# Four-expert mixture in a fused tower: half of the expert groups move from the gather loop to the closing stage, the inverse root moves to VectorE, own rows load from a contiguous copy, and one scan is left behind the loop

## Chip, core and metric

One NeuronCore of a Trainium2 chip runs the whole program. The metric is the device time in microseconds. Engines: PE (TensorE), DVE (VectorE), ACT (ScalarE), POOL (GpSimd), SP (SyncE, which only issues transfers here).

## The reference

A tokenizer (three convolutions with layer norms), then an attention block, and then, on 16384 nodes (128 samples b of 128 tokens t) of 64 channels each, a block that is a graph attention used as a router, followed by four experts:

```python
h = (x_flat @ W_gat).reshape(M, HEADS, NUM_EXPERTS)
a_src = (h * att_src).sum(-1); a_dst = (h * att_dst).sum(-1)
e = leaky_relu(a_src[src] + a_dst[dst], 0.2)      # 262144 edges and a loop for each node
ee = exp(e - segment_max(e, dst)[dst])
alpha = ee / (segment_sum(ee, dst)[dst] + 1e-16)
agg = segment_sum(h[src] * alpha[:, :, None], dst) + b_gat
scores = layernorm(agg, ln_gamma, ln_beta).reshape(M, HEADS, NUM_EXPERTS).mean(1)
topk_s, topk_i = top_k(scores, 2); w = softmax(topk_s)
for ei in range(4):
    g = where(topk_i == ei, w, 0).sum(-1)
    out += g[..., None] * (gelu(x @ W1[ei] + b1[ei]) @ W2[ei] + b2[ei])   # 64 -> 128 -> 64
```

The experts' outputs depend on x alone; only their weights g need the graph.

## The kernel before

The program is a row of stages, each a block of its own with a barrier at its end: the tokenizer with a sort of the edges by destination; `attention`; `graph`, a loop over the sorted edges; and `mix_experts`, the closing stage. The order of the work inside each is written out by hand, one program per engine, with semaphores between them.

**Attention** ends, for each of 16 groups of 8 samples, with SP writing a table to HBM: `node_src` (20 numbers for each node: 4 source scores and the 16 of h) and `node_dst` (4 destination scores), in pieces of 80 and 16 bytes (line 766). It also writes `zT`, the transposed normed tokens that the experts read.

**Graph.** The edges, sorted, lie 2048 to a partition, and are taken in `CHUNKS` = 32 chunks of `CW` = 64 columns. Of the source rows of a chunk, 40 columns come by indirect DMA, one for each column of 128 rows, issued by POOL one behind the other (`gather`, line 1517); SP copies them into a ring of 7 chunks (`serve`, line 1498). The other 24 columns are picked by TensorE: one-hot matrices made by DVE and ACT (`make_hot`, lines 1631, 1634, 1765) times the table (line 1579), two columns a slot, 12 slots a chunk, 384 slots in all. `pick` and `place` (lines 1780, 1795 to 1800) bring the result to the ring. Behind that runs the scan, a softmax with running maximum and sums over sorted edges: for each chunk nine pieces (`scan_piece`: `spread`, `score`, `maximum`, `exponents`, `weigh`, four quarters of `sums`, lines 1808 to 1862) that `SCAN_AT` places in slots. Chunk c holds the scan of chunk c - 4; chunks 12 and 20 (`TWO_SCANS`) hold two, so that from there on it is c - 3 and then c - 2. The last two scans, of chunks 30 and 31, stand behind the loop, each followed by ACT's `weigh`, `keep_max` and `store`. `score` needs the ring's copy of its chunk, `spread` doesn't.

The experts are spread over the same slots (`expert_step`): 128 steps, 8 for each group of 8 samples. Steps 0 to 3 are one expert each: two matmuls of 512 columns (line 1558) and two Gelus (line 1644). Steps 4 to 7 are 8 matmuls of 64 columns each (line 1567), and DVE adds the bias (line 1754). ACT stores each group to `expert_out` in HBM (line 1608).

**Closing stage.** The 128 samples are cut into five chunks of 24, 32, 32, 24 and 16. For each sample POOL fetches the state at each node's last edge by indirect DMA (line 2144). SP loads the own rows (`own`, `dst`), the tokens and the expert outputs. For each chunk DVE computes the gates (`gates`, lines 2031 to 2108); in their midst POOL takes the inverse root by a power (line 2152), behind part of its fetches, and DVE does one group's additions meanwhile. Then the experts' outputs are weighted and added, group by group (`mix`, lines 2013 to 2019); ACT weights the last group of each chunk (line 2131), DVE the others, and SP writes the groups out.

## Time and profile before

| | us |
|---|---|
| runs (median of 3; lowest, highest) | 3821.94; 3805.61, 3823.92 |
| the profiled execution | 3830.81 |
| its span | 3828.9 |

| engine | busy us | share of the span | instructions |
|---|---|---|---|
| PE | 3100.0 | 81% | 14066 |
| DVE | 2559.9 | 67% | 5162 |
| ACT | 1925.0 | 50% | 5472 |
| POOL | 2680.3 | 70% | 2368 |

The span in stages, by the timeline: up to about 1130 us tokenizer and sort, to 1843 attention, the gather loop to about 3540, its tail to 3585.6, then the closing stage. Busy shares are averages over these stages, and TensorE's share says little of the last: it does nothing there. A stage's bound is read from its own waits: an engine that waits for nothing but its own issue sets the pace; one that waits for it does not. The granted clock of TensorE is given as a part of full speed: 1.00 is 2.4 GHz, 0.50 is 1.2 GHz.

### The profile page before, as it was taken

What the parts mean: (1) busy time and instruction counts of PE and PEld (TensorE: products, weight loads), DVE (VectorE), ACT (ScalarE), POOL (GpSimd) and SP (SyncE); (2) the same over time, 40 slices, a digit from 0 to 9 for tenths busy, and PEclk for the clock granted to TensorE, in tenths of its full rate; (3) what the DMA queues carried; (4) which work ended last, traced back from release to release, by engine and by line L of the source; (5) the groups of instructions that cost most, each with busy time, mean ns of one, the idle gap of its engine ahead of it and who ended that gap; (6) DMA issues with size and microseconds to landing.
All of it is one profiled execution on the core that took longest, in us unless ns stands there. A gap on an engine that the chain in (4) does not pass through costs nothing. (4 is left out here: it accounts for less than half of the span.)

```text
span 3828.9 us, 44538 instructions
## 1 busy us (share of the span) xinstructions
PE 3100.0 (81%) x14066; PEld 2444.9 (64%) x14066; DVE 2559.9 (67%) x5162; ACT 1925.0 (50%) x5472; POOL 2680.3 (70%) x2368
## 2 busy tenths in 40 slices
PE   5899989888745778887699999999999999999000
PEld 4677767666534566665477777777777777777000
DVE  5698686767743655554356777787777777777367
ACT  3666666565513444454355555555555555554012
POOL 3577777777437765777577777777777777777474
PEclk9999999898856767887799999999999999999555
DMA  2000000001121211110222333223332333331633
GB/s 95 9 23 20 22 28 14 28 25 32 35 86 38 44 33 32 36 22 18 59 58 66 79 84 84 69 76 78 84 79 69 82 84 84 84 81 35 148 105 75
DMA packets 175809, 220.37 MB, mean 58 GB/s; under 512 B 112083, under 2 KB 142354, under 8 KB 167666
## 3 DMA queue, kind: packets, MB, share of 16 engines
q10 hardware_dynamic: 23184, 121.65, 9.1%
q1 hardware_dynamic: 98850, 76.61, 7.4%
q0 software_dynamic: 53568, 19.73, 5.5%
q8 instruction: 84, 1.38, 0.2%
q14 instruction: 123, 1.01, 0.1%
HBM read 128.36 MB, written 71.06 MB: 52 GB/s over the span
## 5 line engine op out<-in xcount | busy, mean ns | idle before, releaser
L1517 POOL DMA_INDIRECT gathered<-scratch_node_src,gather_index x1280 | 1255.3, 981 | 404.5 <-issue 389.8
L1579 PE MATMUL rows_ps<-table_plane,window_hot 128*128 128x512 f32 x6144 | 1483.6, 400 | 30.0 <-ACT quarter_rows L1684 22.7
L1579 PEld LDWEIGHTS rows_ps<-table_plane,window_hot 128*128 128x128 f32 x6144 | 1150.7, 189 | 357.8 <-issue 62.3
L389 PE MATMUL conv_out<-conv_in,w_conv 128*128 128x512 f32 x3600 | 902.3, 414 | 154.0 <-DVE conv_in L194 99.4
L389 PEld LDWEIGHTS conv_out<-conv_in,w_conv 128*128 128x128 f32 x3600 | 704.5, 196 | 351.1 <-issue 128.2
L1631 ACT ACTIVATE near_squared<-source_rows,window_rows 128x256 f32<-128x256 f32 x768 | 348.5, 502 | 457.6 <-PE rows_ps L1579 457.2
L1765 DVE TENSOR_SCALAR window_hot<-source_rows,window_rows 128x256 fp32r<-128x256 f32 x768 | 248.7, 365 | 302.0 <-PE rows_ps L1579 300.6
L1780 DVE COPY_PREDICATED rows_ps<-window_bits,rows_ps 128x512 f32<-128x512 int32 (+1 forms) x768 | 427.1, 556 | 17.9 <-PE rows_ps L1579 4.7
L226 DVE TENSOR_TENSOR keys<-keys 128x1024 f32<-128x1024 f32 x232 | 331.9, 1471 | 40.7 <-DMA keys<-keys 37.8
L1634 ACT ACTIVATE window_hot<-near_squared,one_column 128x512 fp32r<-128x512 f32 x384 | 277.6, 723 | 12.5
L480 ACT ACTIVATE relu<-relu,stat 128x128 f32<-128x128 f32 (+1 forms) x384 | 158.5, 504 | 169.2 <-POOL stat L551 169.2
L1684 ACT ACTIVATE quarter_rows<-rows_ps 128x256 f32<-128x256 f32 x384 | 146.7, 382 | 156.4 <-DVE rows_ps L1780 144.4
L221 DVE TENSOR_TENSOR keys<-keys 128x512 f32<-128x512 f32 x220 | 189.5, 922 | 1.5
L562 POOL TENSOR_TENSOR relu<-relu,ln_gain 128x1024 f32<-128x1024 f32 (+1 forms) x48 | 144.8, 3017 | 65.1 <-ACT relu L480 64.4
L471 ACT ACTIVATE act_dump<-relu,stat 128x128 bf16<-128x128 f32 (+1 forms) x384 | 155.4, 408 | 46.0 <-POOL stat L539 46.0
L2144 POOL DMA_INDIRECT segment_rows<-scratch_edge_state,end_index x128 | 139.7, 1092 | 38.7 <-issue 38.2
L1065 POOL DMA_INDIRECT edge_blocks<-scratch_sorted_keys,block_of_node x128 | 131.7, 1029 | 45.3 <-issue 33.0
L545 POOL TENSOR_TENSOR stat<-stat,inverse_width 128x8 f32<-128x8 f32 x64 | 37.4, 584 | 147.6 <-ACT act_dump L471 147.3
L549 POOL TENSOR_TENSOR stat<-stat,minus_half 128x8 f32<-128x8 f32 x64 | 136.4, 2131 | 5.0
L1862 DVE TENSOR_TENSOR_SCAN state<-rescale_and_weight,state,weighted 128x64 f32<-128x64 f32 x512 | 139.3, 355 | 0.1
L1644 ACT ACTIVATE expert_hidden<-expert_hidden_ps,b_expert 128x512 f32<-128x512 f32 x128 | 81.0, 684 | 114.8 <-PE expert_hidden_ps L1558 114.7
L1795 DVE COPY_PREDICATED quarter_rows<-window_bits,quarter_rows 128x768 f32<-128x768 int32 (+2 forms) x192 | 129.2, 673 | 4.8 <-ACT quarter_rows L1684 0.5
(333 smaller groups left out, 4516.6 us busy)
## 6 DMA issues: line engine op xcount, KB each, us to landing
source_rows<-scratch_src_rows ACTq DMA_DIRECT2D x32, 1536.0 KB, 7.6
scratch_edge_state<-state ACTq DMA_DIRECT2D x32, 768.0 KB
gathered<-scratch_node_src,gather_index POOLq DMA_INDIRECT x1280
scratch_expert_out<-expert_out ACTq DMA_DIRECT2D x16, 1024.0 KB, 4.0
ring<-gathered SPq DMA_DIRECT2D x32, 400.0 KB, 3.0
x_raw<-in_x_dram ACTq DMA_DIRECT2D x16, 768.0 KB, 4.2
scratch_res<-normed ACTq DMA_DIRECT2D x16, 512.0 KB, 2.7
res_group<-scratch_res SPq DMA_DIRECT2D x16, 512.0 KB
```

Of the source, the lines that this page charges most:

```text
L221: did(nc.vector.tensor_tensor(b[:, up, h], a[:, up, 0], a[:, up, 1], ALU.min if up == h else ALU.max))
L226: did(nc.vector.tensor_tensor(b[:, h], a[:, 0], a[:, 1], ALU.max if h else ALU.min))
L389: m = nc.tensor.matmul(out[:, bank, :].rearrange("p (b j) -> p b j", j=J), wt(a), src[par][:, b, :, dd, kh:kh + J], start=(i == 0 and q == ...
L471: o = act.activation(dump[k][:, b, :], src[:, b, :], ACT.Square, bias=stat[k][:, 1, b:b + 1], accum_out=stat[k][:, 2, b:b + 1])
L480: o = act.activation(src[:, b, :], src[:, b, :], ACT.Identity, scale=stat[k][:, 4, b:b + 1], bias=stat[k][:, 5, b:b + 1])
L1517: pool.indirect_dma_start(stage[par][:, f, :], None, d["node_src"], off(ap=idx[par][:, f:f + 1], axis=0))\
L1579: m = mm(gps[b % 2][:, t, :], pick_hot[b % 2][:, k, 128 * t:128 * t + 128], planes[plane][:, k, :, :].rearrange("p h c -> p (h c)"), start ...
L1631: m = act.activation(near[b % 2][:, k, :], src_row[c % 2][:, 128 * BT * b:128 * BT * (b + 1)], ACT.Square, bias=lo_of[:, 1, 2 + k:3 + k])
L1634: act.activation(pick_hot[b % 2][:, 2:4, :], near[b % 2][:, :, :], ACT.Relu, scale=-1.0, bias=one_col[:, :]).then_inc(S("hot_near"), 1)
L1684: act.activation(quarter[:, BT * b:BT * (b + 1), :], gps[b % 2][:, :, 0:128], ACT.Copy).then_inc(S("quarter"), 1)
L1765: m = v.tensor_scalar(pick_hot[b % 2][:, k, :], row_of, lo_of[:, 0, k:k + 1], None, ALU.is_equal)
L1780: v.copy_predicated(rows[:, :, 0:w], mask, rows[:, :, w:2 * w]).then_inc(S("halved"), 1)
```

## The change

Groups 8 to 15 of the experts leave the loop (`LOOP_GROUPS` = 8, so `expert_step` spreads 64 steps over the same slots). They are computed in the closing stage in 16 tiles of half a group (256 columns): PE does 8 hidden matmuls, ACT 8 Gelus, PE 16 matmuls of 64 columns, and DVE adds the bias from PSUM straight into the table of outputs (`late_outputs`). Two groups stand before the gates of each of the first four chunks. ACT weights two groups instead of one in the chunks with more than 16 samples (`by_act`). The inverse root is a bit trick with three Newton steps on DVE, 12 instructions (`rsqrt`), so POOL only fetches. SP writes a third copy of the node table, `node_rows`, which the closing stage loads in one piece. Chunk 29 holds two scans, and where a chunk's first scan is that of the chunk before it, its pieces begin at slot 2; one scan is left behind the loop.

```diff
@@ attention, SP
+                    sp.dma_start(d["node_rows"][:, bass.ds(g * GB * 24, GB * 24)], tabg[par][:, :, :].rearrange("p b c -> p (b c)")).then_inc(S(f"table_out{par}"), 16)
@@ graph
-TWO_SCANS = (12, 20)
+TWO_SCANS = (12, 20, 29)
+LOOP_GROUPS = 8
...
+        first = 2 if mine[0][0] == c - 1 else 0
         for k, piece in enumerate(mine):
-            at[piece] = (c - ALL_DMA) * NB + k * NB // len(mine)
+            at[piece] = (c - ALL_DMA) * NB + first + k * (NB - first) // len(mine)
...
-            for s in range(CHUNKS - 2, CHUNKS):
+            for s in range(CHUNKS - 1, CHUNKS):
                 for p in PIECES:
                     scan_piece(s, s % 2, s % RING, p)
@@ mix_experts
+        LATE = list(range(LOOP_GROUPS, G))
+        late_before = [LATE[2 * q:2 * q + 2] for q in range(len(chunks) - 1)] + [LATE[2 * len(chunks) - 2:]]
+        by_act = [[g for g in range(b.start // GB, b.stop // GB)][-2 if b.stop - b.start > 2 * GB else -1:] for b in chunks]
...
-            sp.dma_start(own[:, :, :], d["node_src"].rearrange("(b t) c -> t b c", t=128)).then_inc(S("rows_in"), 16)
-            sp.dma_start(dst[:, :, :], d["node_dst"].rearrange("(b t) c -> t b c", t=128)).then_inc(S("rows_in"), 16)
+            sp.dma_start(rows24[:, :, :], d["node_rows"].rearrange("t (b c) -> t b c", c=CH + HEADS)).then_inc(S("rows_in"), 16)
...
+        @block.tensor
+        def _(pe):
+            mm = nc.tensor.matmul
+            pe.wait_ge(S("w_in"), 48)
+            for k in range(2 * len(LATE)):
+                pe.wait_ge(S(f"late_z{k % 2}"), 16 * (k // 2) + 16)
+                for j in range(2 * EXPERTS):
+                    ex, i = j // 2, j % 2
+                    half = slice(LAT * i, LAT * (i + 1))
+                    after(pe, S("late_gelu"), 2 * EXPERTS * k + j - 3)
+                    mm(hps[:, j % 4, 0:HC], w1e[half, ex, :], zg[half, k % 2, :], start=True, stop=True).then_inc(S("late_hidden"), 1)
+                pe.wait_ge(S("late_gelu"), 2 * EXPERTS * (k + 1))
+                for j in range(2):
+                    after(pe, S("late_sb"), 2 * k + j - 3)
+                    for b in range(2):
+                        for ex in range(EXPERTS):
+                            at = b * EXPERTS * LAT + LAT * ex
+                            o = mm(yps[:, (2 * k + j) % 4, at:at + LAT], hid[:, 2 * ex + b, 128 * j:128 * j + 128], w2e[:, ex, :], start=True, stop=True)
+                    o.then_inc(S("late_out"), 1)
@@ mix_experts, vector
+            def rsqrt(to, x, whole, part):
...
+                for _ in range(3):
+                    did(v.tensor_tensor(part, to, to, ALU.mult))
+                    ready()
+                    did(v.scalar_tensor_tensor(part, part, -0.5, x, ALU.mult, ALU.mult))
+                    ready()
+                    did(v.scalar_tensor_tensor(to, part, 1.5, to, ALU.add, ALU.mult))
+                    ready()
...
             for q, b in enumerate(chunks):
+                for g in late_before[q]:
+                    late_outputs(g)
+                if q:
+                    for g in by_act[q - 1]:
+                        mix(g, weighted=True)
                 gates(q, b)
...
+                for g in range(b.start // GB, by_act[q][0]):
                     mix(g)
@@ mix_experts, scalar
+            def late_hidden(g):
+
+                for k in (2 * (g - LOOP_GROUPS), 2 * (g - LOOP_GROUPS) + 1):
+                    if k == 0:
+                        act.wait_ge(S("w_in"), 48)
+                    after(act, S("late_out"), 2 * k)
+                    for j in range(2 * EXPERTS):
+                        act.wait_ge(S("late_hidden"), 2 * EXPERTS * k + j + 1)
+                        act.activation(hid[:, j, :], hps[:, j % 4, 0:HC], ACT.Gelu, bias=b1e[:, j // 2:j // 2 + 1]).then_inc(S("late_gelu"), 1)
+                    if k + 2 < 2 * len(LATE):
+                        load_z(k + 2)
...
             for q, b in enumerate(chunks):
+                for g in late_before[q]:
+                    late_hidden(g)
                 act.wait_ge(S("exponents"), 3 * q + 2)
@@ mix_experts, gpsimd
-                pool.wait_ge(S("variance"), q + 1)
-                nc.gpsimd.tensor_tensor(one[:, 3, b], one[:, 2, b], con[:, 0, b], ALU.pow).then_inc(S("rstd"), 1)
```

How this moves the work on two engines, in the order of their programs. ScalarE in the closing stage before: for the first two chunks, two exponentials and the weighting of one group (32 instructions).

```order
L2124 ACTIVATE edge_and_loop_weight<-edge_and_loop_weight 128x2x96
L2126 ACTIVATE edge_and_loop_weight<-edge_and_loop_weight 128x96
L2131 ACTIVATE expert_outputs<-expert_outputs,max_score 128x64 x32
L2124 ACTIVATE edge_and_loop_weight<-edge_and_loop_weight 128x2x128
L2126 ACTIVATE edge_and_loop_weight<-edge_and_loop_weight 128x128
L2131 ACTIVATE expert_outputs<-expert_outputs,max_score 128x64 x32
```

ScalarE now, from the exponentials of the first chunk to those of the second.

```order
L2219 ACTIVATE edge_and_loop_weight<-edge_and_loop_weight 128x2x96
L2221 ACTIVATE edge_and_loop_weight<-edge_and_loop_weight 128x96
L2227 ACTIVATE expert_outputs<-expert_outputs,max_score 128x64 x64
L2209 ACT_TABLE_LOAD
L2209 ACTIVATE expert_hidden_late<-late_hidden_ps,b_expert_late 128x256 x8
L2199 DMA zT_late<-scratch_zT 128x256
L2209 ACTIVATE expert_hidden_late<-late_hidden_ps,b_expert_late 128x256 x8
L2199 DMA zT_late<-scratch_zT 128x256
L2209 ACTIVATE expert_hidden_late<-late_hidden_ps,b_expert_late 128x256 x8
L2199 DMA zT_late<-scratch_zT 128x256
L2209 ACTIVATE expert_hidden_late<-late_hidden_ps,b_expert_late 128x256 x8
L2199 DMA zT_late<-scratch_zT 128x256
L2219 ACT_TABLE_LOAD
L2219 ACTIVATE edge_and_loop_weight<-edge_and_loop_weight 128x2x128
```

Between the weighting of the first chunk's groups and the second chunk's exponentials there are now 32 Gelus and two loads of a function table.

VectorE before, from the end of the first chunk's gates to the start of the second's: two whole groups are mixed.

```order
L2115 COPY of_each_node<-of_each_node 128x24
L2013 TENSOR_TENSOR expert_outputs<-expert_outputs,max_score 128x2048
L2015 TENSOR_TENSOR expert_outputs<-expert_outputs 128x8x128
L2017 TENSOR_TENSOR expert_outputs<-expert_outputs 128x8x64
L2019 TENSOR_TENSOR tokens<-tokens,expert_outputs 128x512
L2013 TENSOR_TENSOR expert_outputs<-expert_outputs,max_score 128x2048
L2015 TENSOR_TENSOR expert_outputs<-expert_outputs 128x8x128
L2017 TENSOR_TENSOR expert_outputs<-expert_outputs 128x8x64
L2019 TENSOR_TENSOR tokens<-tokens,expert_outputs 128x512
L2031 TENSOR_SCALAR of_each_node<-edge_count 128x32
```

VectorE now, the same stretch.

```order
L2182 COPY of_each_node<-of_each_node 128x24
L2077 TENSOR_TENSOR expert_outputs<-expert_outputs,max_score 128x2048
L2079 TENSOR_TENSOR expert_outputs<-expert_outputs 128x8x128
L2081 TENSOR_TENSOR expert_outputs<-expert_outputs 128x8x64
L2083 TENSOR_TENSOR tokens<-tokens,expert_outputs 128x512
L2052 TENSOR_TENSOR expert_outputs<-late_out_ps,b_expert_late 128x512 x8
L2079 TENSOR_TENSOR expert_outputs<-expert_outputs 128x8x128
L2081 TENSOR_TENSOR expert_outputs<-expert_outputs 128x8x64
L2083 TENSOR_TENSOR tokens<-tokens,expert_outputs 128x512
L2079 TENSOR_TENSOR expert_outputs<-expert_outputs 128x8x128
L2081 TENSOR_TENSOR expert_outputs<-expert_outputs 128x8x64
L2083 TENSOR_TENSOR tokens<-tokens,expert_outputs 128x512
```

One group is mixed whole; then come the eight bias additions of two late groups, the additions of the two groups that ScalarE weighted, and only then the next gates.

## Rows read from the trace of the kernel before

**Rows 1.** The gathers of the loop: one line's instructions (durations, first and last start), waits
```profile
L1517 POOL DMA_INDIRECT gathered<-scratch_node_src,gather_index x1280: 940/944/1692, 1846.5 to 3537.7; - x183
...
  issue: 389.8, 1279
```

**Rows 2.** Busy time of each engine by stretch, with the granted clock
```profile
core 0: us, PE busy (x) PEld busy (x) DVE busy (x) ACT busy (x) POOL busy (x), PEclk, DMA share, GB/s
1872.00:3534.00 1662.00, 1639.22 (x7407) 1283.77 (x7405) 1209.54 (x3298) 931.55 (x1764) 1268.29 (x1293) 1.00 0.29 74
...
1400.00:1600.00 200.00, 163.69 (x929) 133.91 (x927) 108.83 (x224) 92.88 (x227) 131.12 (x112) 0.75 0.17 34
1230.00:1236.00 6.00, 6.00 (x30) 6.00 (x30) 2.35 (x5) 2.90 (x16) 4.04 (x5) 0.50 0.01 3
1634.00:1637.00 3.00, 3.00 (x28) 2.97 (x27) 2.57 (x5) 2.28 (x14) 2.80 (x3) 1.00 0.00 0
```

**Rows 3.** Groups of instructions by line and shape: the experts inside the loop
```profile
L1567 PE MATMUL expert_out_ps<-w_expert,expert_hidden 128*128 128x64 f32 x1024 | 121.1, 271 | 0.0
...
L1644 ACT ACTIVATE expert_hidden<-expert_hidden_ps,b_expert 128x512 f32<-128x512 f32 x128 | 81.0, 684 | 114.8 <-PE expert_hidden_ps L1558 114.7
...
L1558 PE MATMUL expert_hidden_ps<-zT_in,w_expert 64*128 64x512 f32 x256 | 72.3, 641 | 0.0
...
L1754 DVE TENSOR_TENSOR expert_out<-expert_out_ps,b_expert 128x512 f32<-128x512 f32 x65 | 44.0, 677 | 0.3
```

**Rows 4.** Timeline (start, length): the loop's end; and the landing of such a copy
```profile
3540.08 0.47 SPq L1498 DMA_DIRECT2D ring<-gathered  x1
...
3556.60 0.68 DVE L1819 TENSOR_TENSOR score_sum<-ring,dst_scores 128x256 f32<-128x256 f32 x1
...
3568.51 0.17 DVE L1906 COPY join_in<-state 128x20 f32<-128x20 f32 x1
...
ring<-gathered SPq DMA_DIRECT2D x32, 400.0 KB, 3.0
```

**Rows 5.** Timeline: the closing stage starts; gates of its first 24 samples, on DVE
```profile
3585.68 0.19 DVE L2031 TENSOR_SCALAR of_each_node<-edge_count 128x24 f32<-128x24 f32 x1 [7.77 <-PEq L60]
...
3623.75 0.26 DVE L2037 TENSOR_TENSOR edge_and_loop_weight<-segment_rows,of_each_node 128x96 f32<-128x96 f32 x1 [9.94 <-DMA segment_rows<-scratch_edge_state,end_index]
...
3637.84 0.56 DVE L2077 TENSOR_TENSOR segment_rows<-segment_rows,of_each_node 128x384 f32<-128x384 f32 x1 [5.51 <-POOL of_each_node L2152]
...
3645.14 0.18 DVE L2115 COPY of_each_node<-of_each_node 128x24 f32<-128x24 f32 x1
```

**Rows 6.** Timeline: gates and mixing of the second chunk, 32 samples, on DVE and ACT
```profile
3664.87 0.29 DVE L2037 TENSOR_TENSOR edge_and_loop_weight<-segment_rows,of_each_node 128x128 f32<-128x128 f32 x1 [9.12 <-DMA segment_rows<-scratch_edge_state,end_index]
...
3687.69 0.69 DVE L2077 TENSOR_TENSOR segment_rows<-segment_rows,of_each_node 128x512 f32<-128x512 f32 x1 [10.08 <-POOL of_each_node L2152]
...
3696.20 2.29 DVE L2013 TENSOR_TENSOR expert_outputs<-expert_outputs,max_score 128x2048 f32<-128x2048 f32 x1
3696.33 7.75 ACT L2131 ACTIVATE expert_outputs<-expert_outputs,max_score 128x64 f32<-128x64 f32 x32 [1.61 <-DVE of_each_node L2115]
...
3701.12 2.28 DVE L2013 TENSOR_TENSOR expert_outputs<-expert_outputs,max_score 128x2048 f32<-128x2048 f32 x1
```

**Rows 7.** Timeline: the last computing instruction
```profile
3825.25 0.69 DVE L2019 TENSOR_TENSOR tokens<-tokens,expert_outputs 128x512 f32<-128x512 f32 x1
```

**Rows 8.** Timeline: 16 matmuls of 64 columns each (two records each), at either clock
```profile
1229.62 7.09 PE L909 MATMUL bank<-w_mlp,hidden 128*128 128x64 f32 x32
...
1633.32 3.79 PE L909 MATMUL bank<-w_mlp,hidden 128*128 128x64 f32 x32
```

**Rows 9.** Timeline: a change of ACT's function table, and the exponential behind it
```profile
3454.20 1.28 ACT L1656 ACT_TABLE_LOAD   x1
3455.49 0.63 ACT L1656 ACTIVATE rescale_and_weight<-exponents 128x512 f32<-128x512 f32 x1
```

**Rows 10.** Groups by line: a small DVE instruction of the gates
```profile
L2065 DVE TENSOR_SCALAR of_each_node<-of_each_node 128x24 f32<-128x24 f32 (+2 forms) x5 | 1.0, 191 | 0.2
```

More of the change, by code:

```diff
@@ L1898, in _ @@
                     experts(q // 8, q % 8)
-            for s in range(CHUNKS - 2, CHUNKS):
+            for s in range(CHUNKS - 1, CHUNKS):
                 for p in PIECES:
@@ L2134, in _ @@
         @block.gpsimd
         def _(pool):
-            pool.memset(con[:, 0, :], -0.5).then_inc(S("pow_constant"), 1)
-            pool.wait_ge(S("pow_constant"), 1)
-            MEANWHILE = 14
-            def fetch(q, first, last=B):
-                for b in range(chunks[q].start, chunks[q].stop)[first:last]:
-                    pool.indirect_dma_start(seg[:, b, :], None, d["edge_state"], bass.IndirectOffsetOnAxis(ap=end_i[:, b:b + 1], axis=0))\
-                        .then_inc(S(f"ends{q}"), 16)
```

105 lines of the change are left out of this document (69 added, 36 removed).

## The prediction

> **What bounds the kernel now.** I read four views. First, the gathers of the loop by line [rows 1]: POOL issues 1280 of them from 1846.5 us to 3537.7 us, and before 1279 of them it sat idle for nothing but its own issue, 389.8 us in all. It waits for nobody, so the loop's length is that of this one queue: 0.944 + 0.305 us a gather, 1.25 us, and with what stretches some of them (3537.7 - 1846.5)/32 = 52.9 us for each of the 32 chunks. Second, the windows [rows 2]: from 1872 to 3534 us TensorE is busy 1639 of 1662 us. So it is nearly as full as POOL and ends at about the same time, but no gather waits for it. Third, the end of the loop in the timeline [rows 4]: the last gathered chunk is copied to the ring at 3540.08 us, but its scan begins only at 3556.60 us, behind the scan of chunk 30 on the same engine, and ends at 3568.5 us. Fourth, the closing stage, from 3585.68 us to the end of the span, 243.2 us [rows 5, 7]: POOL fetches 128 segment rows and takes the inverse root between them; VectorE waits for rows and for the root.
>
> **The loop.** Eight of 16 groups of experts go. In TensorE's time that is half of 121.1 + 72.3 us [rows 3], 97 us, and half of the 81 us of Gelu and of the 44 us of bias additions. I cost all of it at nothing: POOL's queue covers it, and it still has 1280 gathers at the same price. What is late next is known: VectorE, now ahead, has to wait for the ring (from chunk 30 on, chunk c holds the scan of chunk c-1), and TensorE waits behind it. By TensorE's new pace, (1662 - 97)/32 = 48.9 us a chunk against POOL's 52.9, that only takes back its lead: after the gathers of chunk 30 have landed, a chunk before the last copy's 3543 us and so near 3490 us, nine slots of about 3.8 us are left, so the loop's matmuls end near 3525 us, before the last ring copy.
>
> **The scan at the loop's end.** One scan is left behind the loop. Its first part needs no ring, so its sum of scores (3556.60 us now) starts when the last ring copy lands: 3540.08 + 3.0 = 3543.1 us [rows 4]. That gives 13.5 us. Bounds: nothing, if the loop's own work ends that much later; no more than 13.5, since the copy can't come earlier than the gathers.
>
> **One DMA more per group in attention.** 16 more writes on SP's queue, of which only the last can delay the graph stage: 0.5 us, between nothing and the 3.0 us that the ring copy needs [rows 4].
>
> **The closing stage, in the order of the programs.** The two orders shown above decide this. VectorE adds the late outputs of two groups before each of the first four gates; ScalarE takes their Gelus behind the mixing of the chunk before. So gates, mixing and burst stand one behind the other, and POOL's fetches (128 x 1.25 = 160 us, now without roots) lie beside them and bound nothing: the first 24 rows are there after some 32 us.
>
> *One late tile* is 8 hidden matmuls of 256 columns, 8 Gelus, then 16 matmuls of 64 columns; ScalarE may begin the next tile only when those are done, so they add up. The 16 matmuls take 3.8 us at a granted clock of 1.00, that is 2.4 GHz, and 7.1 us at 0.50, 1.2 GHz [rows 8], with the clocks in [rows 2]. TensorE comes from the idle stretch at 0.50 and has gaps, as in attention, where it was busy 164 of 200 us at 0.75 [rows 2]: I take 5.2 us. A Gelu of 512 elements takes 0.684 us [rows 3]; of 256 I take 0.45 us, 8 make 3.6 us. Two hand-overs between engines I estimate at 0.6 us each. Together **10 us**; at full clock 8.4 us, at half clock 13 us (7.1 + 8 hidden matmuls at twice 0.28 us + 1.4). Sixteen tiles are 160 us (134 to 208).
>
> *Gates.* The first chunk's take 3645.3 - 3623.75 = 21.6 us, of which 5.5 waits for POOL's root [rows 5]; the second's 3696.2 - 3664.87 = 31.3 us, of which 10.1 is that wait and 2.6 the mixing put there [rows 6]. Without them 16.1 and 18.6 us. The three instructions ahead of the fetch's wait, hidden now, add 0.7. The root on VectorE is 12 dependent small instructions of 0.19 us [rows 10] and a gap, 2.7 us. So 24 samples 19.4, 32 samples 22.0, and 16 samples, by the same slope, 16: for the five chunks 98.8 us.
>
> *Mixing.* ScalarE's weighting of a group is 7.75 us [rows 6], two groups 15.6. It stands before each later burst and before the last gates: 4 x 15.6 = 62.4 us. VectorE's additions behind it are 4.92 - 2.3 = 2.6 us a group (3701.12 - 3696.20 is one whole group): 3 x 5.3 + 2.8 = 18.7 us.
>
> *Table changes.* The order shows a load ahead of each burst's Gelus and one ahead of the exponentials. The latter stands right behind the last Gelu and is over before VectorE has its exponents; the former lies on the path: 3 x 1.3 us [rows 9]. The trace shows the exponential 0.01 us behind its load. The Trainium skill (ScalarE: Activation LUTs, "What ACT_TABLE_LOAD costs") puts a drain of about 1.4 us on every switch as well; by that, eight switches cost 21 us instead of 3.9, and the forecast would be some 17 us higher, an estimate from the page. This trace does not agree with it, so the sum goes without.
>
> The sum: weights and the first tile's inputs 6 us (estimate: five issues of about 0.5 and a landing of 3.0), four tiles 40, last addition 1: 47. Gates 98.8. ScalarE mixing 62.4. Three bursts of 40 with load and last addition, less the hidden matmuls made ahead, 124.2. Additions 18.7. Behind the last gates 7.75 + 2.6 + 0.3, and 3.0 from the last instruction to the end of the span [rows 7]: 13.6. Together **364.7 us** against 243.2: +121.5.
>
> With -13.5 and +0.5 the change is **+108 us**. The profiled execution took 3830.8 us (span 3828.9), so it would take 3939; it was 8.9 us above the median of the runs shown, 3821.9, and I forecast that median plus 108: **3930 us**, slower by 2.8%. What a measurement of this kernel can tell from no change is about 0.5%, 19 us.
>
> **Rivals.**
> - *Half clock all through the bursts.* Each burst starts after 40 to 60 us without a matmul, and the granted clock can then stay at 0.50 with TensorE busy all the time, as in the window at 1230 us [rows 2]. Tiles of 13 us: 16 x 3 = +48, 3978 us. Against it: attention, as broken up, has 0.75 on average. The Trainium skill (TensorE: Matmul & The Clock Gate, "HAM oscillation — how this bites in real kernels") says that matmul groups short beside their waits run cold again and again; this is what it would make here. Chance 0.13.
> - *Cheap tiles.* Full clock soon after each start, and hand-overs hidden by the four PSUM buffers: 7.5 us a tile, 16 x 2.5 = -40: 3890 us. Chance 0.13.
> - *TensorE paces the loop after all,* and this is the one that ends on the other side. It ends its loop at 3534 us, 4 us before POOL; should POOL's even cadence only mirror it, the 97 us come off the loop: 3930 - 97 = 3833 us, and 3806 at full clock. It is faster by over 0.5% once a tile takes under 8.1 us (-97 - 30 against +108). For it speaks that both queues end together; against it, that POOL has not one wait for a semaphore between 1846 and 3538 us. Chance 0.03.
> - *The change does not do what it says in one step:* the loop runs into the ring's waits so badly that the scan's 13.5 us are lost: 3944 us, inside the range. Chance 0.05.
> The forecast itself has 0.66.
>
> **How the numbers follow.** The range reaches from the cheap tiles, 3885, to half clock with a few us more, 3985; what is outside is the paced loop and the far ends of the two. Faster by over 0.5% is only the paced loop with fast tiles, 0.01; within 0.5% the rest of that rival, 0.02; slower 0.97.
>
> **What would show it.** In the profile after, the gathers of the loop should still run about 1692 us with no wait but issue, and TensorE's share in the loop fall by some 97 us, with waits of VectorE for the ring in its place. The last scan should start near 3543 us. The closing stage should last about 365 us, with four bursts of late Gelus near 40 us each, VectorE waiting for late outputs some 30 us or more in each of chunks two to four, no wait for segment rows, and POOL done long before the end. Wrong would be: a loop shorter by tens of us; bursts under 30 us; gates that overlap a burst; or a closing stage at POOL's pace.

## The result, and the profile after

| | us |
|---|---|
| before (median of 4; lowest, highest) | 3818.8; 3805.6, 3823.9 |
| changed (median of 4; lowest, highest) | 3946.9; 3944.2, 3953.4 |
| ratio, with its 95% interval | 1.0335 [1.0317, 1.0353] |
| the profiled execution of the changed kernel; its span | 3953.4; 3951.5 |

The changed kernel is slower by 3.35%, 128 us, where 108 were forecast. The chip runs a program in a faster or a slower state; every execution here was in the faster one but two of the four of run 5, which count in that run's median and not in its ratio. Read against [rows 1], the gathers by line:

```profile
L1521 POOL DMA_INDIRECT gathered<-scratch_node_src,gather_index x1280: 940/944/1699, 1847.8 to 3536.1; - x183
...
  issue: 389.8, 1279
```

They wait for nothing but their issue, as before, and end 1688.3 us after the first. The windows, with the same columns as [rows 2] (busy time of PE, PEld, DVE, ACT, POOL, then the granted clock): the loop, and the four bursts of late tiles.

```profile
1872.00:3534.00 1662.00, 1565.40 (x6773) 1227.92 (x6771) 1203.29 (x3317) 881.25 (x1691) 1267.67 (x1295) 0.98 0.27 68
3581.00:3623.00 42.00, 37.48 (x196) 31.82 (x198) 5.62 (x10) 15.44 (x34) 31.92 (x34) 0.66 0.63 235
3659.00:3701.00 42.00, 39.17 (x176) 33.72 (x176) 4.84 (x7) 14.38 (x33) 31.64 (x35) 0.54 0.21 42
3748.00:3791.00 43.00, 39.73 (x190) 34.53 (x192) 5.86 (x9) 14.64 (x34) 0.00 (x0) 0.58 0.04 13
3835.00:3878.00 43.00, 40.23 (x182) 35.06 (x182) 4.84 (x7) 14.40 (x33) 0.00 (x0) 0.54 0.02 7
```

TensorE is busy 1565 us in the loop, 74 less than in [rows 2]. By its groups of instructions the experts' matmuls fell by the forecast 97 us, while the picks, at a granted clock of 0.98 instead of 1.00, grew from 1477.0 to 1484.7 us; the other 15 us are where one group's matmuls overlap the next one's, which a sum of groups counts twice and a window once. In the bursts TensorE is busy 37.5 to 40 us of 42 or 43: it is the bound there, at a granted clock of 0.54 to 0.66. The waits in the loop show what came in place of its work: VectorE waits for the ring, and TensorE for ScalarE's copies behind it (22.7 us before).

```profile
PE rows_ps L1583 <- ACT quarter_rows L1688: 84.5, 55, 21.2
...
DVE score_sum L1823 <- DMA ring<-gathered: 59.9, 8, 22.5
```

The end of the loop in the timeline (start, length): the score of the last scan, and the first instruction behind that scan. They answer to the lines of 3556.60 and 3568.51 us in [rows 4].

```profile
3541.20 0.69 DVE L1823 TENSOR_TENSOR score_sum<-ring,dst_scores 128x256 f32<-128x256 f32 x1 [10.68 <-DMA ring<-gathered]
...
3553.12 0.18 DVE L1910 COPY join_in<-state 128x20 f32<-128x20 f32 x1
```

Both stand 15.4 us earlier than before, 16.7 counted from the first gather. Then the closing stage: its first transfer, the first tile (hidden matmuls, table, Gelus, outputs), the last addition ahead of the first gates, the mixing, and the second burst up to its second tile, with its last addition.

```profile
3570.34 0.33 SPq L1988 DMA_DIRECT2D own_rows<-scratch_node_rows  x1
...
3581.68 2.08 PE L2023 MATMUL late_hidden_ps<-zT_late,w_expert_late 64*128 64x256 f32 x8 [20.93 <-DMA zT_late<-scratch_zT]
...
3582.95 1.28 ACT L2209 ACT_TABLE_LOAD   x1 [21.02 <-PE late_hidden_ps L2023]
...
3622.22 0.69 DVE L2052 TENSOR_TENSOR expert_outputs<-late_out_ps,b_expert_late 128x512 f32<-128x512 f32 x1 [2.52 <-PE late_out_ps L2030]
...
3642.31 15.38 ACT L2227 ACTIVATE expert_outputs<-expert_outputs,max_score 128x64 f32<-128x64 f32 x64 [1.46 <-DVE of_each_node L2182]
...
3657.70 1.28 ACT L2209 ACT_TABLE_LOAD   x1
...
3659.00 1.57 ACT L2209 ACTIVATE expert_hidden_late<-late_hidden_ps,b_expert_late 128x256 f32<-128x256 f32 x4
...
3659.52 2.44 PE L2023 MATMUL late_hidden_ps<-zT_late,w_expert_late 64*128 64x256 f32 x8 [35.34 <-ACT expert_hidden_late L2209]
...
3662.52 7.09 PE L2030 MATMUL late_out_ps<-w_expert_late,expert_hidden_late 128*128 128x64 f32 x32 [0.56 <-ACT expert_hidden_late L2209]
...
3670.86 3.11 ACT L2209 ACTIVATE expert_hidden_late<-late_hidden_ps,b_expert_late 128x256 f32<-128x256 f32 x7 [8.39 <-PE late_hidden_ps L2023]
...
3674.38 4.65 PE L2030 MATMUL late_out_ps<-w_expert_late,expert_hidden_late 128*128 128x64 f32 x32 [0.57 <-ACT expert_hidden_late L2209]
...
3703.07 0.69 DVE L2052 TENSOR_TENSOR expert_outputs<-late_out_ps,b_expert_late 128x512 f32<-128x512 f32 x1 [2.72 <-PE late_out_ps L2030]
```

A tile at half clock is read off from one first Gelu to the next: 3659.00 to 3670.86, 11.86 us. In it lie 3.5 us of eight Gelus with four hidden matmuls beside them, 7.09 us of outputs, and 1.25 us until the next hidden result. The next tile's outputs take 4.65 us, as the clock rises in them. Every burst stands alone between a mixing and the next additions: from its table load to the end of its last addition the second takes 46.1 us (3657.70 to 3703.76). The waits of the closing stage say who is short:

```profile
DVE expert_outputs L2052 <- PE late_out_ps L2030: 190.5, 31, 29.0
...
PE late_hidden_ps L2023 <- ACT expert_hidden_late L2209: 123.8, 5, 43.8
...
ACT edge_and_loop_weight L2221 <- DVE edge_and_loop_weight L2160: 80.9, 5, 18.5
...
POOL segment_rows L2234 <- issue: 38.7, 127, 0.3
```

VectorE waits 190.5 us for late outputs, TensorE 123.8 us for ScalarE to come back from mixing and gates, ScalarE 80.9 us for the gates: each of the three stands idle for long while the others work. POOL waits for its issue alone. The stage lasts from 3570.34 us to the span's end, 381.2 us, 138.0 more than before, and begins 15.3 us earlier; together 122.7 us, against 122.6 between the two spans.

### The profile page after: what moved, and what is told of

The parts are those of the page before. It is cut to its first block and busy times, and to the rows that moved or that the text cites. A ratio compares the mean times of both kernels' runs of the same rounds, so it can differ in the third digit from the quotient of the medians.

```text
span 3951.5 us, 45062 instructions
## 1 busy us (share of the span) xinstructions
PE 3194.3 (81%) x14194; PEld 2532.0 (64%) x14194; DVE 2569.6 (65%) x5217; ACT 1965.8 (50%) x5660; POOL 2644.2 (67%) x2362
## 5 line engine op out<-in xcount | busy, mean ns | idle before, releaser
L1583 PEld LDWEIGHTS rows_ps<-table_plane,window_hot 128*128 128x128 f32 x6144 | 1162.7, 191 | 419.0 <-issue 125.5
L1784 DVE COPY_PREDICATED rows_ps<-window_bits,rows_ps 128x512 f32<-128x512 int32 (+1 forms) x768 | 427.8, 557 | 17.9 <-PE rows_ps L1583 4.6
L221 DVE TENSOR_TENSOR keys<-keys 128x512 f32<-128x512 f32 x220 | 199.5, 968 | 1.5
L2023 PE MATMUL late_hidden_ps<-zT_late,w_expert_late 64*128 64x256 f32 x256 | 67.8, 651 | 144.8 <-ACT expert_hidden_late L2209 123.8
L2234 POOL DMA_INDIRECT segment_rows<-scratch_edge_state,end_index x128 | 129.8, 1014 | 45.9 <-issue 38.7
L2052 DVE TENSOR_TENSOR expert_outputs<-late_out_ps,b_expert_late 128x512 f32<-128x512 f32 x32 | 22.1, 692 | 195.6 <-PE late_out_ps L2030 190.5
L2023 PEld LDWEIGHTS late_hidden_ps<-zT_late,w_expert_late 64*128 64x128 f32 x256 | 45.5, 307 | 158.3 <-ACT expert_hidden_late L2209 132.7
```

Of the source, the lines that this page charges most:

```text
L221: did(nc.vector.tensor_tensor(b[:, up, h], a[:, up, 0], a[:, up, 1], ALU.min if up == h else ALU.max))
L1583: m = mm(gps[b % 2][:, t, :], pick_hot[b % 2][:, k, 128 * t:128 * t + 128], planes[plane][:, k, :, :].rearrange("p h c -> p (h c)"), start ...
L1784: v.copy_predicated(rows[:, :, 0:w], mask, rows[:, :, w:2 * w]).then_inc(S("halved"), 1)
L2023: mm(hps[:, j % 4, 0:HC], w1e[half, ex, :], zg[half, k % 2, :], start=True, stop=True).then_inc(S("late_hidden"), 1)
```

## The experiments

The profiled executions start the gather loop at different times (1825.7 to 1847.8 us, the two kernels above at 1846.5 and 1847.8), so I count from the first gather. "Slots' end" is the start of the last reduction into the ring, with which the loop's own work ends; "closing" is from the first copy behind the last scan to the end of the span. Each ratio is against runs of the kernel before on the same chip, whose medians lay between 3819.1 and 3822.9 us.

| kernel | median us | ratio [95%] | last gather | slots' end | last score | closing |
|---|---|---|---|---|---|---|
| before | 3818.8 | 1 | 1691.2 | 1691.7 | 1710.1 | 260.4 |
| changed | 3946.9 | 1.0335 [1.0317, 1.0353] | 1688.3 | 1681.3 | 1693.4 | 398.4 |
| 1 all in the loop | 3804.0 | 0.9950 [0.9933, 0.9967] | 1691.7 | 1709.6 | 1711.1 | 245.1 |
| 2 one scan alone | 3817.3 | 0.9994 [0.9981, 1.0007] | 1689.2 | 1707.1 | 1708.5 | 260.3 |
| 3 under the gates | 3877.8 | 1.0154 [1.0130, 1.0178] | 1689.4 | 1681.2 | 1694.4 | 331.6 |
| 4 twelve in the loop | 3846.3 | 1.0068 [1.0047, 1.0090] | 1686.9 | 1681.1 | 1691.7 | 303.3 |
| 5 warm, half the rows | 4146.2 | 1.0765 [1.0663, 1.0866] | 1686.8 | 1679.8 | 1691.8 | 599.2 |
| 6 twelve, spread | 3792.6 | 0.9925 [0.9905, 0.9944] | 1684.2 | 1679.7 | 1689.2 | 255.2 |
| 7 fourteen, spread | 3786.7 | 0.9920 [0.9894, 0.9947] | 1688.2 | 1693.6 | 1695.0 | 245.2 |
| 8 root alone | 3800.7 | 0.9947 [0.9931, 0.9964] | 1689.6 | 1691.9 | 1710.4 | 241.4 |
| 9 warm, all rows | 3938.0 | 1.0300 [1.0280, 1.0321] | 1691.2 | 1684.2 | 1696.2 | 389.0 |
| 10 fourteen, mixed within | 3786.3 | 0.9908 [0.9891, 0.9924] | 1688.0 | 1693.4 | 1694.9 | 242.3 |
| 11 own rows alone | 3820.4 | 1.0002 [0.9989, 1.0016] | 1690.3 | 1693.9 | 1712.3 | 260.4 |
| 12 fourteen, two scans | 3793.3 | 0.9931 [0.9913, 0.9949] | 1686.2 | 1677.9 | 1696.4 | 246.1 |

**1. All groups back in the loop.** The rest of the change stays.

```diff
-LOOP_GROUPS = 8
+LOOP_GROUPS = 16
```

> The changed kernel with all 16 groups back in the loop; inverse root on VectorE, contiguous own rows and one scan behind the loop stay. Theory (the four bursts, one behind the other with gates and mixing, are the whole loss): the closing stage of the changed kernel, 381 us, loses 44.8 + 42.4 + 44.5 us of bursts and some 20 us of its start (gates begin once 24 rows are there, some 32 us in), so about 229 us; the closing stage still starts 13 to 15 us earlier than in the kernel before. About 3795 us, faster than before by 27 us (0.7%). Rival 1 (with TensorE full again the loop's own slots end late and take back the scan's gain): about 3810 us. Rival 2 (the moved experts had relieved the loop by something that the trace does not show): the gathers end later than at 3538 us.

Faster than before by 17 us, and the two halves of that are not as expected. The closing stage is 15.3 us shorter than before (expected 14) and 153.3 us shorter than that of the changed kernel: late work is the whole loss. But the loop's end has gained nothing: the last score starts 1.0 us later than before. Rival 1 holds there, and the scan's 13.5 us are in doubt.

**2. The scan alone.** The kernel before with `TWO_SCANS` and `scan_slots` of the change.

```diff
-TWO_SCANS = (12, 20)
+TWO_SCANS = (12, 20, 29)
...
-            for s in range(CHUNKS - 2, CHUNKS):
+            for s in range(CHUNKS - 1, CHUNKS):
```

> The kernel before with only the scan's placement changed: one scan left behind the loop. Theory: the score of the last scan begins at the landing of the last ring copy, near 3543 us instead of 3556.6, the closing stage is unchanged at 243 us: -13 to -15 us, about 3806 us. Rival (TensorE full, so that VectorE's waits for the ring delay the loop's last slots): less than 5 us gained.

The rival holds: the ratio takes in 1, and from the first gather the last score gains 1.6 us. Its timeline at the end of the loop: the landed copy waits at the ring for the slots.

```profile
3521.64 0.47 SPq L1499 DMA_DIRECT2D ring<-gathered  x1
...
3537.27 0.34 DVE L1801 TENSOR_REDUCE ring<-picked_scores 128x48 f32<-128x192 f32 x1
...
3538.73 0.68 DVE L1820 TENSOR_TENSOR score_sum<-ring,dst_scores 128x256 f32<-128x256 f32 x1
```

The last gathers are copied at 3521.64 us, but the slots' last reduction is at 3537.27 us, 15.4 us later after the first gather than before (1707.1 against 1691.7), and the score follows it at once. The scan that was taken from behind the slots made the slots longer by nearly its own length. Where that happened the windows show, chunk 29 with its two scans first, then the chunk behind it:

```profile
3378.00:3431.00 53.00, 41.97 (x154) 30.60 (x153) 37.99 (x114) 28.37 (x50) 40.51 (x42) 0.87 0.20 53
3431.00:3484.00 53.00, 53.00 (x261) 44.03 (x260) 41.13 (x110) 29.58 (x57) 40.51 (x42) 1.00 0.26 71
```

TensorE is busy 42.0 of 53 us there, with a granted clock of 0.87, and 53.0 of 53 in the next stretch. It stood still twice in chunk 29, 5.5 us for ScalarE's copy of the picked rows and 5.6 us where the profile names nobody, beside the engines that do two scans in this chunk; and it has no slack to make it good.

**3. One of two late groups beside the gates.** ScalarE takes it between the two exponentials; VectorE fetches its outputs from PSUM behind the gates.

```diff
...
                 act.activation(w[:, :, b, :], w[:, :, b, :], ACT.Exp).then_inc(S("weights"), 1)
+                for g in late_during[q]:
+                    late_hidden(g)
```

> The changed kernel, but of the two late groups of each chunk one is taken by ScalarE between the two exponentials of the gates, beside VectorE's work there, and its four outputs wait in PSUM until the gates are done. Theory (the price of a burst is that it stands behind the gates and not beside them): each of four groups costs only what it sticks out of the gates, some 5 us instead of 22: -50 to -70 us, about 3885 us. Rival (the tiles disturb the gates, or get longer as TensorE's clock stays at half): under 25 us gained.

69 us faster than the changed kernel by the medians, and 66.8 us in the closing stage: the theory's figure. The timeline on ScalarE, second chunk: exponential, table, two tiles, table, and the second exponential.

```profile
3666.04 0.42 ACT L2222 ACTIVATE edge_and_loop_weight<-edge_and_loop_weight 128x256 f32<-128x256 f32 x1 [11.78 <-DVE of_each_node L2109]
3666.47 1.28 ACT L2212 ACT_TABLE_LOAD   x1
...
3667.76 1.56 ACT L2212 ACTIVATE expert_hidden_late<-late_hidden_ps,b_expert_late 128x256 f32<-128x256 f32 x4
...
3679.63 1.63 ACT L2212 ACTIVATE expert_hidden_late<-late_hidden_ps,b_expert_late 128x256 f32<-128x256 f32 x4 [8.39 <-PE late_hidden_ps L2024]
...
3683.12 1.28 ACT L2226 ACT_TABLE_LOAD   x1
...
3684.98 0.31 ACT L2226 ACTIVATE edge_and_loop_weight<-edge_and_loop_weight 128x128 f32<-128x128 f32 x1 [0.58 <-DVE edge_and_loop_weight L2161]
```

The Gelus lie inside the gates, and VectorE asked for the second exponential only at 3684.98 us, 0.58 us after the table was there. With the same tiles, the same work and the same mean clock (0.54 from the stage's first transfer to its end, in both kernels), the place alone was worth 67 us.

**4. Twelve groups in the loop**, four late, in two bursts.

```diff
-LOOP_GROUPS = 8
+LOOP_GROUPS = 12
```

> The changed kernel with 12 groups in the loop and 4 late, so 8 late tiles instead of 16, in two bursts. Theory (each tile costs about 11 us, nothing comes back from the loop): the bursts three and four, 42.4 + 44.5 us, go: about 3860 us, 87 us faster than the changed kernel. Rival (TensorE does pace the loop): the loop gets longer by up to 48 us with four groups more in it, and the gain is only some 40 us.

101 us under the changed kernel; the rival is out, since the last score comes at 1691.7 us from the first gather, no later than with eight groups in the loop. The gain is 14 us more than expected: bursts three and four with their table loads take 89.5 us, and the closing stage fell by 95.1. The closing stages of 0, 8 and 16 late tiles are 245.1, 303.3 and 398.4 us. The second eight cost 11.9 us each, with their table loads. The first eight cost 7.3: part of them lies where VectorE waits for the first segment rows anyway.

**5. TensorE kept at work ahead of bursts two to four**, with matmuls over 64 rows, like the hidden layer's.

```diff
+                    if j == 3 and k and k % 4 == 0:
+                        pe.wait_ge(S("late_sb"), 2 * k - 3)
+                        for _ in range(130):
+                            mm(yps[:, 0, 0:HC], w1e[half, ex, :], zg[half, k % 2, :], start=True, stop=True)
```

> The changed kernel with 130 matmuls of 256 columns more, whose result nobody reads, ahead of each of the bursts two to four, while TensorE would stand idle beside the gates and the mixing. Theory (the tiles of 11 us instead of 10 are due to the half clock at which TensorE comes out of 40 us of idleness): the bursts run at a granted clock near 1.00, tiles of some 8.4 us, 12 x 2.7 = -32 us, about 3915 us. Rival (the gaps inside the tiles, each time some 5 us of Gelus and hand-overs, bring the clock down again at once, or the clock is no matter): bursts still over 40 us, less than 10 us gained, or a loss if the added matmuls last into the burst.

Neither: in the traced execution the added matmuls went at half clock throughout, took 333.4 us, 0.85 us each and 111 us in each of the three places, and so made each burst late. A window in the first place:

```profile
3640.00:3700.00 60.00, 60.00 (x142) 47.03 (x141) 10.21 (x31) 18.51 (x70) 45.98 (x47) 0.50 0.22 58
```

TensorE is busy 60.00 of 60 us, at a granted clock of 0.50. All added matmuls in the groups by line (two records each):

```profile
L2027 PE MATMUL late_out_ps<-zT_late,w_expert_late 64*128 64x256 f32 x780 | 333.4, 631 | 0.0
```

Being busy alone did not raise the clock here, and what a higher clock would do for the tiles stayed open; hence run 9. The traced execution took 4152.3 us, the others 4081.3, 4140.2 and 4163.0; how the added matmuls ran in those, no trace shows.

**9. The same with 80 matmuls over all 128 rows.**

```diff
-                        for _ in range(130):
-                            mm(yps[:, 0, 0:HC], w1e[half, ex, :], zg[half, k % 2, :], start=True, stop=True)
+                        for _ in range(80):
+                            mm(yps[:, 0, 0:HC], w1e[:, ex, :], w2e[:, :, :], start=True, stop=True)
```

> As the run with 130 added matmuls ahead of the bursts two to four (they ran at a granted clock of 0.50 for 80 us without a gap, and made bursts late), but 80 of them, and each over all 128 rows instead of the 64 of the hidden layer. Theory (the clock rises when the whole array works, as in the loop, and half of it was not enough): the granted clock goes to 1.00 within these matmuls, they take some 30 us and hide beside gates and mixing, the bursts that follow get shorter: about 3915 to 3940 us. Rival (the clock stays at 0.50 whatever is put there): the 80 last over 50 us, each burst is late by 7 us or more, about 3970 us.

Windows: the first 9 us of the added matmuls, a later stretch of them, the outputs of the first tile behind them, and those of the second and third.

```profile
3616.20:3625.00 8.80, 8.80 (x36) 7.64 (x37) 7.79 (x23) 0.36 (x1) 6.67 (x8) 0.89 0.10 13
3643.00:3651.80 8.80, 8.80 (x42) 7.54 (x40) 0.00 (x0) 8.77 (x32) 6.67 (x8) 1.00 0.12 10
3654.00:3660.00 6.00, 5.77 (x34) 5.66 (x34) 0.71 (x2) 0.17 (x1) 4.71 (x5) 0.65 0.16 32
3664.00:3672.00 8.00, 7.44 (x35) 7.17 (x36) 0.85 (x2) 0.66 (x2) 6.17 (x7) 0.50 0.17 27
3676.00:3681.00 5.00, 4.44 (x39) 4.32 (x40) 1.29 (x2) 0.52 (x2) 3.78 (x5) 0.97 0.66 197
```

The clock is at 0.89 on average in the first 9 us and then at 1.00, and the added matmuls hide beside gates and mixing. But behind them the first tile's outputs already have 0.65, the second's 0.50: the burst itself lets the clock fall. Its first tile takes 10.2 us instead of 11.9, and the closing stage shrinks by 9.4 us, at the low end of what was expected. The third tile's outputs have 0.97, and it takes 8.3 us, while the Gelus ahead of them stood at 0.54. So it is the half clock in a tile's outputs that makes it 11 to 12 us instead of 8, and work put ahead of a burst buys little more than its first tile.

**6 and 7. Few late groups, each beside other work.** Edit 3 with 12 groups in the loop (late 12 at the start of the stage, 13 to 15 beside the gates of chunks 0 to 2), and with 14, as in the diff.

```diff
-LOOP_GROUPS = 8
+LOOP_GROUPS = 14
...
+        late_before = [[14],[],[],[],[]]
+        late_during = [[],[15],[],[],[]]
```

> 12 groups in the loop; of the four late ones, one at the start of the closing stage, where VectorE waits for the first segment rows anyway, and one between the two exponentials of the gates of each of the chunks 0 to 2. Theory (a late group costs only what it sticks out of the work beside it; the loop gets its 16 to 18 us as with four late groups in the earlier run): closing stage of the all-in-loop kernel, 245 us from the last scan's end, plus some 15 us, the end of the loop 18 us earlier than before: about 3800 us, 18 to 20 us under before, equal to the all-in-loop kernel. Rival (late work beside the gates slows the gates or the mixing by its own): over 3815 us.

> 14 groups in the loop; one late group at the start of the closing stage, where VectorE waits for the first segment rows, one beside the gates of chunk 1. Theory (the scan's gain needs only some 15 us of TensorE's time out of the loop, and two groups are 24 us): the loop ends 13 to 18 us earlier, the closing stage is 245 + 5 us: about 3796 us, the fastest of all. Rival (TensorE's relief comes only where the matmuls at the end of the loop go, and the steps are spread evenly: a share of 1/8 of them in the last chunks is too little): the loop ends less than 8 us earlier, about 3805 us.

Run 6 gained 26 us and run 7 32 us against before. Two spread groups cost the closing stage 0.1 us over that of run 1 (245.2 against 245.1), four cost 10.1; and two are enough for the loop's end, where the last score is 15.1 us earlier than before. The rival to run 7 falls. Its timeline shows what bounds the end now: slots and ring copy meet.

```profile
3516.18 0.47 SPq L1502 DMA_DIRECT2D ring<-gathered  x1
...
3519.27 0.34 DVE L1804 TENSOR_REDUCE ring<-picked_scores 128x48 f32<-128x192 f32 x1
...
3520.74 0.68 DVE L1823 TENSOR_TENSOR score_sum<-ring,dst_scores 128x256 f32<-128x256 f32 x1
```

**8. The root alone** on VectorE, in the kernel before; POOL only fetches, and `mix` of the group before still stands behind the root.

```diff
-                v.tensor_scalar(var, var, 1.0 / 16, EPS, ALU.mult, ALU.add).then_inc(S("variance"), 1)
+                did(v.tensor_scalar(var, var, 1.0 / 16, EPS, ALU.mult, ALU.add))
+                ready()
+                rsqrt(rstd, var, pen, mean)
...
-                dve.wait_ge(S("rstd"), q + 1)
```

> The kernel before with only the inverse root moved: 12 small instructions on VectorE in place of the power on POOL, POOL only fetches; the loop, the scans and the experts' place as before. Theory (the waits for the root, 5.5 and 10.1 us in the first two chunks, go and 2.7 us come for each chunk): the closing stage shrinks from 243 to some 230 us, about 3808 us. Rival (POOL's fetches bound the stage, so that the rows' waits grow by what the root's shrink): no change, 3820 us.

The closing stage is 19.0 us shorter than before, the median 18 us lower: more than expected, since the 13 us came from the first two chunks' waits alone (5.5 + 10.1, less one root of 2.7; with all five roots they leave 2). The waits of the closing stage before (us in total, times, longest) have one for POOL's root over all five chunks, and one for the segment rows:

```profile
DVE segment_rows L2077 <- POOL of_each_node L2152: 33.4, 5, 10.1
...
DVE edge_and_loop_weight L2037 <- DMA segment_rows<-scratch_edge_state,end_index: 24.4, 3, 9.9
```

In run 8 the first is gone and the second, which the rival had growing, is what it was:

```profile
DVE edge_and_loop_weight L2053 <- DMA segment_rows<-scratch_edge_state,end_index: 24.3, 3, 9.8
```

33.4 less five roots of 2.7 us is 19.9, near the 19.0 measured. Of the whole change this is the part that pays.

**10. Mixing placed as before**, one group of each chunk by ScalarE, added in the midst of the next gates; otherwise run 7.

```diff
-        by_act = [[g for g in range(b.start // GB, b.stop // GB)][-2 if b.stop - b.start > 2 * GB else -1:] for b in chunks]
+        by_act = [[g for g in range(b.start // GB, b.stop // GB)][-1:] for b in chunks]
...
                 rsqrt(rstd, var, pen, mean)
+                if q:
+                    for g in by_act[q - 1]:
+                        mix(g, weighted=True)
```

> The kernel with 14 groups in the loop and two spread late groups, but ScalarE weights one group of each chunk only, and VectorE adds it behind the root in the midst of the next gates, as in the kernel before. The kernel with the root alone moved had a closing stage of 241.4 us from the last scan's end, against 245.1 us of the all-in-loop kernel with two groups by ScalarE. Theory (VectorE waits for the weighting of two groups longer than it saves): 4 us less, about 3783 us. Rival (with one late group beside the gates of chunk 1 ScalarE comes late to the weighting): no difference, 3787 us.

The closing stage is 2.9 us shorter, the medians are equal (3786.3 and 3786.7): nothing that the runs can tell apart.

**11. Own rows alone**, the third table and its load in the kernel before.

```diff
-            sp.dma_start(own[:, :, :], d["node_src"].rearrange("(b t) c -> t b c", t=128)).then_inc(S("rows_in"), 16)
-            sp.dma_start(dst[:, :, :], d["node_dst"].rearrange("(b t) c -> t b c", t=128)).then_inc(S("rows_in"), 16)
+            sp.dma_start(rows24[:, :, :], d["node_rows"].rearrange("t (b c) -> t b c", c=CH + HEADS)).then_inc(S("rows_in"), 16)
```

> The kernel before with only the third copy of the node table and its load in one piece. Theory (own rows lie beside the fetch of the first 24 segment rows, which takes 30 us either way, and the 16 writes more cost 0.5 us): no change, 3819 us, within 3 us. Rival 1 (the 16 writes delay attention): 3825 us and more. Rival 2 (the two scattered loads kept queues from the segment rows): 5 us or more gained.

No change, ratio 1.0002 [0.9989, 1.0016]; closing stage 260.4 us, as before. VectorE waits 9.6 us for its vectors and rows, where its longest wait was 27.4, but 35.8 us for segment rows, where it was 24.4, and 39.6 us for the root, where it was 33.4: the other waits took its place, 85.0 us in all against 85.2.

**12. Run 7 with the scans as before**, two behind the loop. It is the fourth corner of scan by relief.

```diff
-TWO_SCANS = (12, 20, 29)
+TWO_SCANS = (12, 20)
...
-            for s in range(CHUNKS - 1, CHUNKS):
+            for s in range(CHUNKS - 2, CHUNKS):
                 for p in PIECES:
```

> The kernel with 14 groups in the loop and two spread late groups, but with the scans placed as in the kernel before: two stand behind the loop. The one scan alone, with all experts in the loop, ended at 1720.5 us from the first gather instead of 1722.0; with two groups out of the loop at 1707.0. Theory (the scan's gain needs TensorE's relief, and the relief alone gains nothing, since POOL's queue ends the loop): the last scan ends again at some 1722 us, 15 us later than with one scan: about 3802 us. Rival (the relief alone ends the loop earlier): under 3795 us.

My theory falls. The last score comes at 1696.4 us, 1.4 later than in run 7 and 13.7 earlier than before.

```profile
3521.12 0.34 DVE L1804 TENSOR_REDUCE ring<-picked_scores 128x48 f32<-128x192 f32 x1
...
3522.58 0.69 DVE L1823 TENSOR_TENSOR score_sum<-ring,dst_scores 128x256 f32<-128x256 f32 x1
...
3531.81 0.47 SPq L1502 DMA_DIRECT2D ring<-gathered  x1
...
3539.57 0.68 DVE L1823 TENSOR_TENSOR score_sum<-ring,dst_scores 128x256 f32<-128x256 f32 x1
```

The slots end at 3521.12 us, before the last copy to the ring at 3531.81 us. Scan 30 follows at once, and scan 31 begins 17 us after it (3539.57), when the ring's copy has landed for some 5 us. The four corners, last score from the first gather:

| | two scans behind the loop | one scan behind the loop |
|---|---|---|
| 16 groups in the loop | 1710.1 (before) | 1708.5 (run 2), 1711.1 (run 1) |
| 14 groups in the loop | 1696.4 (run 12) | 1695.0 (run 7) |

The experts' leaving is worth 14 us in either column, the scan's new place 1.5 us or nothing in either row. Each corner is one or two traced executions; those with the loop of before (before, runs 8 and 11) lie at 1710.1, 1710.4 and 1712.3, so that 14 us are clear of the noise and 1.5 are not.

## Why the prediction was right, and where it was not

The side and the range held, and so did the mechanism of the closing stage, where the bursts stand one behind the other with gates and mixing. What the prediction said of the loop's end did not, and there its number came out by luck. In its own steps:

- **The loop's length is POOL's:** held. 1688 us with no wait but issue.
- **The experts' leaving costs and gives nothing in the loop:** wrong, and this step failed. Two lines of the kernel before, just ahead of those in [rows 4], show it: the slots' last reduction, and scan 30's score.

```profile
3538.17 0.34 DVE L1800 TENSOR_REDUCE ring<-picked_scores 128x48 f32<-128x192 f32 x1
...
3539.62 0.68 DVE L1819 TENSOR_TENSOR score_sum<-ring,dst_scores 128x256 f32<-128x256 f32 x1
```

  Scan 30's work follows right behind the slots, so the loop's end was the slots' end plus two scans, 30.3 us in all, and not POOL's last gather. Run 12 takes 1/8 of the experts out, changes nothing else in the loop, and gains 13.7 us. The experts took time of three engines; which of them held the slots back is read from the waits of the kernel before in the loop:

```profile
ACT near_squared L1631 <- PE rows_ps L1579: 457.2, 279, 10.7
...
PE rows_ps L1579 <- ACT quarter_rows L1684: 22.7, 23, 3.6
```

  ScalarE waits 457.2 us for TensorE's picks (VectorE 300.6), TensorE 22.7 us for ScalarE. So it is TensorE's pace that set the slots' end; no run relieved TensorE alone.
- **The scan's new place gives 13.5 us:** wrong in its cause. Runs 1, 2 and 12 give it 1.5 us at most: inside the slots a scan costs nearly what it cost behind them. The number came out (15.4 us in the trace) because both ways end at the same floor, the landing of the last ring copy, from which I had worked it out. Two errors of 13.5 us stood against each other, and that they cancelled was luck. My rival on the ring's waits looked at the wrong thing as well: what takes the gain back is a full TensorE, not the ring.
- **TensorE's loop share falls by 97 us:** 74 by the windows, 97 by its groups. VectorE waits for the ring, as forecast.
- **The rival that TensorE paces the loop** is right for its last 14 us and wrong for the other 83: with 2, 4 or 8 groups out (runs 7, 4, changed) the last score comes at 1695.0, 1691.7 and 1693.4 us.
- **The closing stage:** forecast +121.5, measured +138.0. By terms:

| term | forecast | measured |
|---|---|---|
| start, four tiles, last addition | 47 | 52.6 |
| three bursts | 124.2 | 135.6 |
| gates of five chunks | 98.8 | 100.0 |
| ScalarE's mixing before them | 62.4 | 61.6 |
| VectorE's additions behind it | 18.7 | 17.9 |
| behind the last gates | 13.6 | 13.5 |

The 16.5 us too few are in the first two terms, 17.0 us, less 0.5 in the others. *The tile*: I took 10 us, at a mean clock of 0.75; the twelve of bursts two to four average 11.0 (their first Gelus to the ends of their last additions are 44.8, 42.4 and 44.6 us) at 0.54 to 0.58. The lower end of my price was good, 8.4 us at full clock (its terms, 3.8 + 3.6 + 1.2, add up to 8.6): a tile whose outputs had the full clock took 8.3 in run 9 (3673.05 to 3681.36 us, Gelu to Gelu; 0.81 on average over the tile). At half clock it is 11.9 and not 13, as the hidden matmuls lie in part beside the Gelus. What I took wrong was the share of time at each: attention's 0.75 [rows 2] was no guide, half clock was the rule. *The start*: the first matmul came 11.3 us after the stage's first transfer, not 6. I had three weight loads and the tokens land in 3.0 us, the ring copy's time; the chain has 9.1 us from the issue of the first tile's tokens to their landing. The sum had also left out the table load of this burst, 1.28 us between the first hidden matmul and the first Gelu; the four tiles themselves took no more than the 40 us forecast.
- **Table loads** cost 1.28 us ahead of a burst and nothing behind it, as the sum had it for bursts two to four. Behind the load at 3657.70 us the Gelu starts at 3659.00, 1.30 us later. The Trainium skill (ScalarE: Activation LUTs, "What ACT_TABLE_LOAD costs") adds a drain of about 1.4 us to each switch; this trace doesn't agree, and leaves 0.02 us for one.
- **The clock.** I gave the half-clock rival 0.13. By the clock it was nearer than my own value: 0.54 to 0.58 in bursts two to four. By the time it was not (3978 us against my 3930, measured 3947), since its tile of 13 us was too dear. The Trainium skill (TensorE: Matmul & The Clock Gate, "HAM oscillation — how this bites in real kernels") describes short groups of matmuls behind waits of TensorE that start cold again and again. The trace agrees that a burst behind some 40 us of idleness starts at half clock; beyond that it shows 0.66, 0.54, 0.58 and 0.54 over bursts in which TensorE was busy for 89% of the time or more, and full clock only in the outputs of single tiles.

## What to carry to other kernels

Work moved out of a full stage costs what it sticks out of the work beside it, not its own length: with four of the eight late groups beside the gates instead of behind them the stage is 67 us shorter, and two of them beside other work cost nothing, for a gain of 14 us in the loop. Ask of the end of a loop separately what its length is made of: the queue that never waits sets the pace, but what follows the loop may hang on another engine that is equally full. When a forecast's sum comes out, test its terms one by one; here two were wrong by the same amount with opposite signs. And undo each part of a change alone: the root, 19 us, was hidden in a change that lost 128.

## What the runs showed of the hardware

- 130 matmuls of 64 rows by 256 columns, one behind the other without a gap, stayed at a granted clock of 0.50 in the one traced execution of run 5 (60.00 of 60 us busy); 80 of 128 rows by 256 columns had 0.89 in their first 9 us and then 1.00 (run 9). In the second burst of the changed kernel TensorE was busy 39.17 of 42 us and had 0.54. No run separates what makes the difference.
- The clock that was won ahead of a burst (1.00) was down to 0.50 in its second tile, and back at 0.97 in the third tile's outputs (run 9).
- The gather loop began between 1825.7 and 1847.8 us in executions whose code up to there is nearly the same, so time stamps of two profiles can't be subtracted without a common start.
